# Last layer of a two-layer network: the place of four exponentials on ScalarE, and experts dealt over 53 half-steps instead of 55

### What does this kernel compute?

```python
def _L1_ffn_ref(hidden_states, W_q, keys, down_embed, up_embed, gate_w, up_w, down_w):
    # n = 2048 tokens, h = 512, INTER = 2048, NUM_KEYS = 64, TOP_K = 8
    queries = (hidden_states @ W_q).reshape(2, n, RETRIEVAL // 2)
    routing = jnp.einsum('tnd,tdk->tnk', queries, keys)
    scores2, idx2 = jax.lax.top_k(routing, TOP_K)
    sx, sy = (scores2[0], scores2[1])
    ix, iy = (idx2[0], idx2[1])
    all_scores = (sx[:, :, None] + sy[:, None, :]).reshape(n, TOP_K * TOP_K)
    all_idx = (ix[:, :, None] * NUM_KEYS + iy[:, None, :]).reshape(n, TOP_K * TOP_K)
    scores, pk = jax.lax.top_k(all_scores, TOP_K)
    indices = jnp.take_along_axis(all_idx, pk, axis=-1)
    de = down_embed[indices]
    ue = up_embed[indices]
    x = hidden_states.reshape(n, h)
    ew = jnp.einsum('nh,nkh->nk', x, de)
    ew = jax.nn.silu(ew) * jax.nn.softmax(scores, axis=-1)
    experts_states = jnp.einsum('nk,nkh->nh', ew, ue).reshape(b, s, h)
    mlp = jax.nn.silu(x @ gate_w) * (x @ up_w) @ down_w
    return mlp.reshape(b, s, h) + experts_states
```

### What does the change do?

It does three things, all in the last stage. ScalarE computes the exponentials of `choose(n)` not in half-step (n, 1) ahead of the gates of step n + 1, but in half-step (n + 1, 0) behind them; their number stays four, and so does that of `choose` and `find_rows` on VectorE. The 64 groups of experts are dealt over half-steps 9 to 61 instead of 9 to 63. The half-steps that take two groups are then 9, 13, 18, 23, 28, 33, 37, 42, 47, 52 and 57; before they were 9, 15, 21, 27, 33, 39, 45, 51 and 57. And the last group's rows are added in half-step 62 instead of behind half-step 63.

```diff
-    FIRST = 2 * ROUTES + 1
+    FIRST, LATEST = 2 * ROUTES + 1, 2 * STEPS - 2
...
     for g in range(GROUPS):
-        taken[FIRST + g * (2 * STEPS - FIRST) // GROUPS].append(g)
+        taken[FIRST + g * (LATEST - FIRST) // GROUPS].append(g)
...
                 if n:
                     gates(act, n, j)
-                if j == 1 and n < ROUTES:
-                    exps(n)
+                if j == 0 and 0 < n <= ROUTES:
+                    exps(n - 1)
                 for g in taken[2 * n + j]:
                     silus(g)
...
                         add_experts(pending.pop())
                     pending.append(g)
-        add_experts(pending.pop())
+                if 2 * n + j == LATEST:
+                    add_experts(pending.pop())
         add_y(STEPS - 1)
```

### What did one profiled run look like?

One profiled execution on the slowest core, in us unless ns is written; L12 is line 12 of the kernel. 1 busy time (PEld: TensorE's weight loads), 2 busy tenths in 40 slices (PEclk: granted clock), 3 DMA queues, 4 the chain that ended last, 5 costly groups with the idle time before them and its releaser, 6 DMA issues.

```text
span 2052.5 us, 33384 instructions
## 1 busy us (share of the span) xinstructions
PE 1996.5 (97%) x12656; PEld 1648.4 (80%) x12656; DVE 1287.4 (63%) x2265; ACT 795.3 (39%) x2371; POOL 531.1 (26%) x579
## 2 busy tenths in 40 slices
PE   6999999999999989999999999999999999999998
PEld 5888888888888877878887777777787788888886
DVE  5555555655555554343335478888768787787787
ACT  5555555755555552211112345455432222222221
POOL 3222222321223224310102333333210222222231
PEclk9999999999999999999999999999999999999999
DMA  6100000200011102120113100000112355554555
GB/s 230 51 5 7 5 5 10 78 29 31 26 57 52 50 32 85 49 83 6 56 49 108 58 20 20 15 18 21 46 52 72 118 195 185 185 190 157 190 172 186
DMA packets 76487, 154.16 MB, mean 75 GB/s; under 512 B 8816, under 2 KB 31088, under 8 KB 76400
## 3 DMA queue, kind: packets, MB, share of 16 engines
q0 software_dynamic: 23712, 87.04, 12.7%
q1 hardware_dynamic: 52688, 65.97, 9.7%
HBM read 136.21 MB, written 16.78 MB: 75 GB/s over the span
## 4 chain that ended last, share of the span: by engine, by line
PE 86%; DVE 6%; issue 3%; DMA 2%; ACT 2%; POOL 1%; DVEq 0%; POOLq 0%; ACTq 0%; SPq 0%
PE four_banks L48 34%; PE bank L48 33%; PE four_banks L340 4%; PE four_banks L395 3%; PE bank L1452 3%; PE four_banks L1523 2%; PE bank L1561 1%; PE bank L410 1%; PE four_banks L410 1%; PE bank L1549 1%; DVE l_rotB L1920 1%; PE four_banks L1540 1%; DVE l_roped L1928 1%; DMA xres<-in_wq 1%; PE bank L340 1%
## 5 line engine op out<-in xcount | busy, mean ns | idle before, releaser
L2339 POOL DMA_INDIRECT m_ring<-in_table,m_row x128 | 126.6, 989 | 390.6 <-DVE l_x_all L2452 284.2
L48 PE MATMUL four_banks<-l_yT_hi,m_hi 128*128 128x512 f32 x512 | 199.4, 389 | 0.0
L48 PE MATMUL four_banks<-l_yT_lo,m_hi 128*128 128x512 f32 x512 | 199.2, 389 | 0.0
L1120 DVE TENSOR_SCALAR f_relu<-bank,f_b 128x512 f32<-128x512 f32 x64 | 48.0, 750 | 163.5 <-ACT f_h_hi L1063 163.5
L511 ACT ACTIVATE prob<-four_banks,mx,rms 128x128 f32<-128x128 f32 x256 | 114.0, 462 | 92.4 <-DVE mx L645 92.4
L1063 ACT ACTIVATE f_h_hi<-bank,f_b 128x512 fp32r<-128x512 f32 x64 | 44.1, 689 | 258.1 <-PE bank L48 258.1
L289 POOL TENSOR_TENSOR rms<-ssq,constants 128x8 f32<-128x8 f32 x64 | 13.1, 205 | 434.0 <-ACT junk L496 261.9
L48 PEld LDWEIGHTS four_banks<-l_yT_hi,m_hi 128*128 128x128 f32 x512 | 96.1, 188 | 20.1 <-issue 0.2
L2316 ACT ACTIVATE m_act_of<-m_dot,l_ln_y 128x2 f32<-128x2 f32 x64 | 19.0, 296 | 240.7 <-DVE m_junk L2442 240.7
L48 PEld LDWEIGHTS four_banks<-l_yT_lo,m_hi 128*128 128x128 f32 x512 | 96.1, 188 | 20.0
L48 PE MATMUL four_banks<-wo_hi,oT_hi 128*128 128x512 f32 x256 | 106.7, 417 | 4.7 <-DVE oT_lo L660 4.7
(11 more groups left out here) (304 smaller groups left out, 5589.1 us busy)
## 6 DMA issues: line engine op xcount, KB each, us to landing
f_stage<-in_w POOLq DMA_DIRECT2D x14, 512.0 KB, 4.5
f_x_in<-x SPq DMA_DIRECT2D x18, 256.0 KB, 2.9
ctx_in<-in_ctxT SPq DMA_DIRECT2D x32, 128.0 KB, 2.5
x_in<-in_x SPq DMA_DIRECT2D x16, 256.0 KB, 2.6
x<-xres SPq DMA_DIRECT2D x16, 256.0 KB, 2.0
x<-l_x_all SPq DMA_DIRECT2D x16, 256.0 KB, 2.0
m_stage<-in_gate SPq DMA_DIRECT2D x8, 512.0 KB, 6.4
m_stage<-in_up SPq DMA_DIRECT2D x8, 512.0 KB, 7.3
```

Of the source, the lines that this page charges most:

```text
L48: mm = pe.matmul(out, st, mv, start=first and n == 0, stop=last and n == len(terms) - 1)
L1120: dve.tensor_scalar(relu[m % 2][:], bank[HB[m % 2]][:], b12[:, layer, m:m + 1], 0.0, ALU.add, ALU.max).then_inc(S["relu_ready"], 1)
L2339: pool.indirect_dma_start(ring[slot][:], None, table, bass.IndirectOffsetOnAxis(ap=row[:, tile_of(g), k:k + 1], axis=0)).then_inc(S[f"got{ ...
```

### How fast was the old version?

| | |
|---|---|
| time, median of 3 runs (us) | 2052.64 (2051.55 to 2055.68) |
| the profiled execution: its own time, its span (us) | 2054.23, 2052.5 |
| mean granted TensorE clock | 0.989 of full |
| TensorE (PE) busy | 1996.5 us, 97% of the span |
| VectorE (DVE) busy | 1287.4 us, 63% |
| ScalarE (ACT) busy | 795.3 us, 39% |
| GpSimd (POOL) busy | 531.1 us, 26% |
| PE share of the chain that ended last | 86% |

### What was expected?

TensorE was taken to bound the last stage, at 8.16 us a half-step. From 2052.6 us, less 3.1 (exponentials), 3.3 (end) and 0.9 (third wait), plus 1.5 of new waits: 2046.8 us, range 2044.2 to 2050.2.

### Did it help?

The kernel needs nearly the same time, 0.36% less.

| | before | after |
|---|---|---|
| time, median (us) | 2052.64 (7 runs) | 2044.81 (7 runs, 2043.33 to 2046.38) |
| ratio, 95% interval | | 0.9964 (0.9954 to 0.9975) |
| span of the profiled execution (us) | 2052.5 | 2041.6 |
| waits of PE from 1490 us on | 3, 4.0 us | none |
| from the first down product to the end of the last matmul | 516.5 us | 511.7 us |

A forecast was written before the change was run, and what follows sets the result against it.

The forecast's parts named there:

- The exponentials: Choosing stretch: the 2.2 us bridge between choose and the multiply goes, and two TensorE waits vanish, 3.1 us.
- The end: After the last matmul: without a dot group and two expert groups ahead, add_y ends at 2044.85, 3.3 us earlier.
- The third wait: TensorE's wait at 1711 us, behind a half-step with two groups and a weight cut, goes: 0.9 us.
- new waits from the denser dealing: Eleven half-steps take two groups instead of nine, 28 and 52 with add_y and cut: 1.5 us of waits charged.
- The strongest way to the other side: Six crowded double half-steps wait on gathers, TensorE standing about 2 us behind each, 12 us in all: about 2057 us.

### Why was the prediction right, and which term was mis-sized?

The prediction gave 2046.8 us (2044.2 to 2050.2); the change takes the kernel from 2052.64 to 2044.81 us. The gain has two main parts, each measured without the other: TensorE's two waits of 1.64 and 1.47 us in the stretch where VectorE chooses the experts are gone (with the exponentials moved alone the kernel took 2048.78 us, ratio 0.9980), and the expert work behind the last product is gone (with the new dealing alone and two groups in half-step 15 instead of 13, ratio 0.9981; that run is without the 0.9 us wait near half-step 21 too). The two ratios multiply to 0.9961, and the whole change has 0.9964 (0.9954 to 0.9975).

**The exponentials.** The prediction said that the exponential, a table load of 1.28 us and the silu stand between `choose` and the next multiply, 2.2 us, and that the two waits of TensorE in that stretch, 3.1 us, go with them. That was right: in the trace after, the multiply starts as `choose` ends, and VectorE's multiply of half-step 6 starts 2.7 us behind TensorE's gate and up instead of 7.1 us. It left out what a wait costs besides its idle time: the stage with no waits takes 511.7 us, and one with two waits of 3.07 us takes 515.5, so about 0.7 us more go with two stops. In timed runs the move is worth 4.1 us by its ratio. The page "ScalarE: Activation LUTs" of the Trainium skill, section "What ACT_TABLE_LOAD costs", puts a switch of tables at 1283 ns of load and some 1380 ns of drain. The load agrees with the trace's 1.28 us; the drain is not seen here: the load starts 0.02 us behind the activation before it, and the exponential 0.01 us behind the load. By that page's total the bridge would have been longer than the 2.2 us measured; the measurement decides here.

**The end.** The prediction had VectorE's last `add_y` end 0.7 us behind the last matmul instead of 4.0 us, 3.3 us less, since dot products of 1.4 us and expert rows of 3.4 us no longer stand between the last product and it. Measured: the last `add_y` ends 0.7 us behind the last matmul, and the piece from the last matmul to the end of the span went from 8.4 to 4.9 us, 3.5 us.

**The third wait.** The prediction had the 0.9 us wait of TensorE behind half-step 21 go, since that half-step no longer takes two groups. It went; with the two groups put back there, TensorE waited 0.45 us again. The prediction's reason is only a part: two kernels that kept the two groups there but had the exponentials moved had 0.20 us of it and none.

**The mis-sized term: new waits from the denser dealing.** The prediction charged 1.5 us of new waits, for eleven half-steps with two groups instead of nine, and two of them, 28 and 52, with an `add_y` and a weight cut too. In the profiled execution TensorE waits nowhere. The count of VectorE's work was right: half-step 28 was put at 12.2 us and takes 11.98 us, from multiply to multiply. VectorE in the kernel after, at the multiplies of half-steps 28, 29 and 30:

```profile
1745.75 0.69 DVE L2354 TENSOR_TENSOR m_gated<-m_gated,four_banks 128x512 f32<-128x512 f32 x1 [0.63 <-PE four_banks L48]
...
1757.73 0.69 DVE L2354 TENSOR_TENSOR m_gated<-m_gated,four_banks 128x512 f32<-128x512 f32 x1
...
1765.59 0.69 DVE L2354 TENSOR_TENSOR m_gated<-m_gated,four_banks 128x512 f32<-128x512 f32 x1 [0.20 <-DVE l_x_all L2452]
```

PE's side of the same time, in the chain of waits after:

```profile
1740.20 5.44 PE four_banks L48 x24
...
1756.52 5.44 PE four_banks L48 x24
...
1764.68 5.44 PE four_banks L48 x24
1770.12 2.72 PE bank L48 x12
```

VectorE enters 28 only 0.1 us behind the end of PE's gate and up (1740.20 + 5.44 = 1745.64), and 30 some 3.6 us behind it (1756.52 + 5.44 = 1761.96). The down products of 30 start at 1770.12 and ask at first for a quarter of `add_y` only, done near 1765.59 + 2.0 + 0.7 = 1768.3. So 1.8 us of reserve were left behind the half-step with the most work. The wrong step was to ask only how much work one half-step holds; what decides is how late VectorE enters it, and how long it then waits for a gather. The tightest place of the kernel after was another, half-step 38, behind 37 with its two groups, a weight cut and a gather:

```profile
1829.82 0.75 DVE L2442 SCALAR_TENSOR_TENSOR m_junk<-m_x_in,l_ln_y,m_ring 128x512 bf16<-128x512 f32 x1 [1.62 <-DMA m_ring<-in_table,m_row]
...
1832.43 0.69 DVE L2354 TENSOR_TENSOR m_gated<-m_gated,four_banks 128x512 f32<-128x512 f32 x1 [0.20 <-DVE l_x_all L2452]
```

The first quarter of `add_y` is done near 1832.43 + 2.0 + 0.7 = 1835.1, and the down products of 38 ask for it at 1770.12 + 8 x 8.16 = 1835.4: 0.3 us of reserve. That no wait came at all was in part luck, in the fastest of seven executions; in another kernel with the same dealing, where that gather was waited for 2.71 us, TensorE stood 0.93 us at this place.

Lateness and gather wait add up. The odd half-steps 13, 21 and 37 hold a weight cut and, in some kernels, two groups as well, and an `add_y` follows. The table has, for these, how late VectorE's multiply starts behind the end of TensorE's gate and up (taken as 5.44 us from the start of the first of their 24 matmuls in the timeline), how long VectorE then waits for a gather in the half-step, and how long TensorE waits behind it (us):

| kernel, half-step | late on entry | gather | sum | TensorE waits |
|---|---|---|---|---|
| before, 21 | 0.9 | 4.2 | 5.0 | 0.89 |
| before, but with the groups of 62 and 63 taken in 59 and 61, half-step 21 | 1.8 | 3.5 | 5.3 | 1.18 |
| before, but with the exponentials moved, 21 | 0.9 | 3.5 | 4.3 | 0.20 |
| before, but with both of these changes, 21 | 0.9 | 3.0 | 3.8 | none |
| after, but with two groups in 21 instead of 23 | 3.9 | 0.6 | 4.5 | 0.45 |
| only the dealing changed, 13 | 4.1 | 1.7 | 5.7 | 1.75 |
| the same once more, 13 | 4.2 | 1.1 | 5.3 | 1.30 |
| the same once more, 37 | 2.3 | 2.7 | 5.0 | 0.93 |
| after, 13 | 1.1 | 2.0 | 3.0 | none |
| after, 37 | 2.2 | 1.6 | 3.9 | none |

In every row TensorE waits for what the sum has over about 4.1 us (4.0 to 4.1 in the seven rows with a wait).

Three changed kernels show it from the other side. Dealt over 51 half-steps, the kernel takes 2049.30 us, about 4 us more than with the change: VectorE enters 28 already 4 us late there, and TensorE waits 1.68 us. With the new dealing but the exponentials left where they were (2052.51 us), TensorE waits 1.75 us behind half-step 13 and the kernel gains nothing that the noise lets see (0.9997); with the two groups in 15 instead of 13, the gain of the dealing is there (0.9981). And with only the last groups pressed into half-steps 57 to 61, TensorE waits 2.61 us for the last product, which eats the shorter end whole (1.0003). The prediction's charge would have suited the dealing alone in size, though the wait came behind 13 and not behind 28 or 52; it treated the parts of the change as independent, and the moved exponentials are what makes the dense half-step 13 free.

**The strongest way to the other side**, 12 us of waits from six crowded half-steps, did not come about: the gathers are waited for 11.1 us in all by VectorE after, against 11.8 us before, in eleven pieces of at most 2.0 us instead of seven of up to 4.2.

**What stays open.** By the traces the new dealing alone should gain 2 to 3 us (the end 3.6 us shorter, the stage 0.8 to 1.5 us longer); timed, it gains 0.6 us, with an interval from 2.5 us faster to 1.2 us slower. Two profiled executions differ by 0.7 us in the stage and by 3.4 us ahead of it, so the timed median may hold longer waits than either trace, but which ones was not seen. The first of the two executions was also the fastest of eleven, 2048.56 us against a median of 2052.51. Why the same gather is waited for 3.0 us in one kernel and 4.2 us in another was not settled either, nor was whether the timed runs of the changed kernel hold short waits that its one trace has not.

### What carries over to other kernels?

Where an engine with little idle time feeds one that is always busy, write down for each slot how late it may come and how late it does come; a slot that holds 12 us of work in 8.16 us was free when entered 0.1 us late and cost 1.7 us when entered 4.1 us late. Add the waits for transfers in the slot to the lateness before comparing it with the reserve: with 0.3 us left, a gather that came 1.1 us later cost 0.9 us. Move work off the engine's handshake first (here a function behind the gate that the other engine waits for), and only then spend the room on denser slots: the two changes together gave 7.5 us, the denser slots alone 0.6 us, within the noise. Work taken from the end has to be spread; pressed into the last slots it gave back 3.6 of 3.6 us.

### What did the runs show of the hardware?

The granted TensorE clock fell within the last matmuls after a short stop, in one of two kernels. In the kernel that takes the last groups in half-steps 57 to 61 and has the exponentials moved, TensorE stood 2.53 us ahead of its last twelve matmuls; by stretch:

```profile
core 0: us, PE busy (x) PEld busy (x) DVE busy (x) ACT busy (x) POOL busy (x), PEclk, DMA share, GB/s
2038.80:2041.00 2.20, 2.12 (x7) 1.69 (x8) 0.72 (x2) 0.00 (x0) 0.00 (x0) 0.73 0.00 0
2041.00:2043.50 2.50, 2.49 (x7) 1.51 (x5) 1.38 (x2) 0.00 (x0) 0.00 (x0) 0.56 0.56 210
```

From the fifth on, the matmuls start 0.43 us apart instead of 0.23, near half of full speed, so 1.2 instead of 2.4 GHz, and the twelve take 4.6 us. With the same end and the exponentials unmoved, TensorE stood 2.61 us at the same place, the clock stayed at 1.00, and the twelve took 3.0 us; in the changed kernel, without a stop, they take 2.9. So one stop of about 2.6 us cost 0.1 us besides its idle time and another 1.7 us; what makes the difference was not seen.
